# A butterfly fold split between the load phase and a phase fused with projection and norm, and each last norm chunk moved into attention

**Trace summary.** One profiled execution on the slowest core, in us unless ns is written; L12 is line 12 of the kernel. 1 busy time (PEld: TensorE's weight loads), 2 busy tenths in 40 slices (PEclk: granted clock), 3 DMA queues, 4 the chain that ended last, 5 costly groups with the idle time before them and its releaser, 6 DMA issues. The chain is left out here.

```text
span 2338.3 us, 30708 instructions
## 1 busy us (share of the span) xinstructions
PE 2110.3 (90%) x10652; PEld 1151.4 (49%) x10652; DVE 1374.7 (59%) x2688; ACT 1034.1 (44%) x1756; POOL 1361.9 (58%) x749
## 2 busy tenths in 40 slices
PE   7899999999696978999999997678998999989886
PEld 3444444454373744444444542345555555555544
DVE  5666666675397636666666752456465464655543
ACT  2344545545283314454445451344544545454341
POOL 1389999999101013899999994464435455453421
PEclk8999999999798989999999998889999999999998
DMA  2000000000400000000000004122102021110102
GB/s 91 1 5 10 10 6 10 10 10 10 145 1 0 28 0 1 5 10 5 10 10 10 10 10 169 51 68 55 28 27 64 19 69 49 37 36 18 37 1 72
DMA packets 55842, 70.60 MB, mean 30 GB/s; under 512 B 19860, under 2 KB 30745, under 8 KB 55449
## 3 DMA queue, kind: packets, MB, share of 16 engines
q1 hardware_dynamic: 52444, 67.20, 9.4%
q10 hardware_dynamic: 3260, 1.64, 0.2%
HBM read 39.32 MB, written 12.58 MB: 22 GB/s over the span
## 5 line engine op out<-in xcount | busy, mean ns | idle before, releaser
L517 POOL TENSOR_TENSOR att_psum_p<-att_probs,att_psum_p 128x1024 f32<-128x1024 f32 (+1 forms) x342 | 811.6, 2373 | 58.6 <-ACT att_probs L566 15.6
L619 DVE TENSOR_REDUCE att_mx<-att_ring 128x1 f32<-128x400 f32 (+1 forms) x1024 | 521.7, 568 | 264.3 <-PE att_ring L690 262.2
L566 ACT ACTIVATE att_probs<-att_st 128x1024 f32<-128x1024 f32 (+1 forms) x416 | 416.4, 1023 | 329.5 <-PE att_st L713 236.9
L731 PE MATMUL att_av<-att_probs,att_v 128*64 128x512 f32 (+1 forms) x1664 | 399.4, 604 | 0.0
L690 PE MATMUL att_ring<-att_k_hi,att_q_hi 64*128 64x400 f32 (+1 forms) x1024 | 271.4, 407 | 12.4 <-DVE att_mx L619 4.9
L1825 POOL TENSOR_TENSOR l_raw<-l_raw,l_rden 128x512 f32<-128x512 f32 x128 | 132.8, 1039 | 252.7 <-DVE l_rden L1783 252.7
L690 PEld LDWEIGHTS att_ring<-att_k_hi,att_q_hi 64*128 64x128 f32 x1024 | 146.8, 184 | 185.1 <-DVE att_mx L619 108.0
L713 PE MATMUL att_st<-att_q_hi,att_kd_hi 64*128 64x512 f32 (+1 forms) x832 | 199.0, 425 | 2.2 <-ACT att_v L558 1.4
L731 PEld LDWEIGHTS att_av<-att_probs,att_v 128*64 128x64 f32 (+1 forms) x1664 | 102.5, 136 | 191.7 <-issue 166.0
L1672 ACT ACTIVATE l_raw<-l_raw,l_low 128x256 f32<-128x256 f32 x256 | 127.9, 500 | 123.2 <-DVE l_low L1775 122.4
L713 PE MATMUL att_st<-att_q_lo,att_kd_hi 64*128 64x512 f32 (+1 forms) x832 | 182.0, 392 | 0.0
(11 more groups left out here) (229 smaller groups left out, 3554.1 us busy)
## 6 DMA issues: line engine op xcount, KB each, us to landing
l_t_sin<-l_raw SPq DMA_DIRECT2D x256, 64.0 KB, 2.0
o_scratch<-att_o_sb SPq DMA_DIRECT2D x32, 256.0 KB, 2.4
all_table<-in_c_rotary_dram SPq DMA_DIRECT2D x8, 1024.0 KB, 5.6
fold_o<-o_scratch SPq DMA_DIRECT2D x4, 1024.0 KB, 6.6
out_o<-o_scratch SPq DMA_DIRECT2D x4, 1024.0 KB, 9.9
all_wqkv<-in_L_ffn_wqkv_dram SPq DMA_DIRECT2D x2, 1536.0 KB, 9.3
l_w<-in_L_ffn_w_dram SPq DMA_DIRECT2D x2, 1364.0 KB, 6.7
load_xin<-in_x_dram SPq DMA_DIRECT2D x4, 512.0 KB, 6.9
```

The lines of the kernel that those rows point to most:

```text
L517: pool.tensor_tensor(psum_p[0:rows, g % 2, :, :], probs[0:rows, n % PBUFS, :, :], a[0:rows], ALU.add).then_inc(summed, 1)
L566: act.activation(probs[0:rows, n % PBUFS, :, :], st[0:rows, n % 2, :, :], ACT.Exp, scale=DH ** -0.5).then_inc(exped, 1)
L619: dve.reduce_max(mx[:, g % 2, 4 * h + u, t:t + 1], ring[:, (r + h) % RINGS, 0:MCOLS[t][1]], AX.X).then_inc(ring_read, 1)
L731: last = pe.matmul(av[halves[h], :], v[0:rows, kt, cols], probs[0:rows, n % PBUFS, h, :], start=kt == 0, stop=kt == KT - 1)
```

**Old kernel.**

| What | Value |
|---|---|
| Median of three runs | 2342.97 us |
| Profiled execution, its span | 2340.08 us, 2338.3 us |
| Mean granted clock of TensorE | 0.965 |
| Busy PE, DVE, ACT, POOL | 90%, 59%, 44%, 58% |
| Load phase | 0 to about 42.8 us |
| Attention 0 | 42.8 to about 605.3 us |
| Fold with output projection | 605.3 to about 711.6 us |
| Norm | 711.6 to about 741.2 us |
| Feed-forward | 741.2 to about 863.8 us |

**Task.**

```python
x = x + xattn(layernorm(x), ctx)         # 8 heads, 1601 keys; out @ Wo + bo
h = layernorm(x)
h = h @ W_exp + b_exp                    # 256 -> 1024
h = butterfly(h, up_weights, 1024) + up_bias      # 10 stages, each mixes i with i ^ 2**stage
h = gelu(h)
h = butterfly(h, down_weights, 1024)     # 10 stages
x = x + h @ W_con + b_con + down_bias    # 1024 -> 256
```

**Patch.** The fold's first half now runs in the load phase. The weights of stages 0 to 5 are loaded as pairs and spread over the partitions by products with one-hot matrices (`hot`), VectorE multiplies them up to a 128 x 64 pattern per tile (`grow`), and GpSimd applies stage 6 (`last_stage`). That gives each tile's seven stages as one 128 x 128 matrix. TensorE applies the up matrices to the transposed W_exp and transposes the down ones. The results (`exp_u`, `within_t`, the factors of the three stages across tiles and the biases) stay on chip through attention 0.

`mid_phase` replaces the fold and norm phases. It makes the 48 items across tiles, the output projection and the norm of all four chunks side by side, and its projection weights and first chunk of attention rows are already loaded by attention 0. The norm of the fourth chunk leaves the load phase and the feed-forward, and goes to the beginning of attention 0 and attention 1.

```diff
+def mid_phase(nc, a, ident, w_up, b_up, w_down, b_out, o_dram, o_first, o_w, fold, resid, hn, ones_mean, eps):
+        norm = Norm(s, resid, hn, ones_mean, eps, 1, (added, lambda c: DT * (c + 1)))
+        @block.tensor
...
+            def apply_down(n):
+                r = DOWN_OUT + n
+                pe.wait_ge(act_freed, r - 1)
+                pe.wait_ge(combined, UPS + DOWN_READY[n])
+                for j in range(2):
+                    t = 2 * n + j
+                    last = pe.matmul(ring[:, r % 2, j * D:(j + 1) * D], fold.within_t[:, t, :], con[1][:, t, :], start=True, stop=True)
+                last.then_inc(ring_full, 1)
+            out_product(0, 0)          # four products of 128x128 by 128x512 each
+            out_product(0, 1)
+            out_product(1, 0)
+            norm.mean(pe, 0)
+            out_product(1, 1)
+            out_product(2, 0)
+            norm.variance(pe, 0)
+            norm.mean(pe, 1)
+            out_product(2, 1)
+            turn_up()                  # transposes of the folded up weight
+            norm.variance(pe, 1)
+            norm.mean(pe, 2)
+            out_product(3, 0)
+            out_product(3, 1)
+            norm.variance(pe, 2)
+            norm.mean(pe, 3)
+            norm.variance(pe, 3)
+            for n in range(4):
+                apply_down(n)
+        @block.scalar
...
+            keep(7, 0)                 # scales of 8 tiles
+            keep(8, 0)
+            keep(9, 0)
+            norm.square(act, 0)
+            keep(9, 1, range(4))
+            norm.root(act, 0)
+            norm.square(act, 1)
+            keep(9, 1, range(4, HT0))
+            for n in range(4):
+                take(UP_OUT + n, w_up[:, k, half * CH:(half + 1) * CH])
+            norm.root(act, 1)
...
+        @block.vector
...
+            combine(7, 0)
+            combine(8, 0)
+            add(0)
+            combine(9, 0)
+            norm.centre(dve, 0)
+            add(1)
+            combine(9, 1, range(4))
+            norm.centre(dve, 1)
+            norm.invert(dve, 0)
+            add(2)
+            combine(9, 1, range(4, HT0))
+            norm.invert(dve, 1)
+            combine(8, 1, range(4))
+            norm.centre(dve, 2)
+            add(3)
+            combine(8, 1, range(4, HT0))
+            norm.centre(dve, 3)
+            combine(7, 1, range(4))
+            norm.invert(dve, 2)
+            combine(7, 1, range(4, HT0))
+            norm.invert(dve, 3)
 # load_phase
+            sp.dma_start(exp[:, :, :], a["L0_ffn_W_exp"].rearrange("(k p) h -> p k h", p=P)).then_inc(exp_in, 16)
+            sp.dma_start(hot[:, :, :, :], a["c_hot"]).then_inc(hot_in, 16)
+            for d, w in enumerate((up_w, down_w)):
+                for st in range(SPREAD):
...
+                    sp.dma_start(pairs[0:count, d, at:at + size].rearrange("h (t e) -> h t e", t=HT0),
+                                 w[st].rearrange("(t h l) i j -> h t (l i j)", t=HT0, h=count)).then_inc(pairs_in, 16)
+            for d, w in enumerate((up_w, down_w)):
+                sp.dma_start(last_pairs[:, d, :, :], w[SPREAD].rearrange("k i j -> k (i j)").unsqueeze(0).broadcast_to([P, HT0 * P // 2, 4])).then_inc(last_in, 16)
             load_attention_weights(sp, w_in, *weights)
...
+            def last_stage(d):         # GpSimd
...
+                for j in range(2):
+                    rows = slice(j * P // 2, (j + 1) * P // 2)
+                    pool.tensor_tensor(out[rows], factors[rows, :, :, :, j], before[rows], ALU.mult).then_inc(whole, 1)
+                    pool.wait_ge(whole, 2 * d + j + 1)
-            norm.scale_all(pool)
+            norm.scale(pool, 0)
+            norm.scale(pool, 1)
+            last_stage(0)
+            norm.scale(pool, 2)
+            last_stage(1)
...
+            for n in range(len(groups)):
+                turn(n)
+                if 7 <= n < 11:
+                    turn_exp(n - 7)
+                if n == 11:
+                    spread_weights(0)  # 12 products, 16 to 512 columns
+                if n == 13:
+                    spread_weights(1)
+            for t in range(HT0):
+                apply_up(t)
+            for n in range(2):
+                turn_down(n)
 # attention_order
+    out = first + v[1:3] + norm("mean") + m[:1] + v[3:4] + m[1:2] + norm("centre") + v[4:5] + norm("square") + m[2:4] + norm("variance") + m[4:5] + v[5:6]
+    out += norm("root") + m[5:7] + v[6:7] + m[7:9] + v[7:8] + m[9:11] + v[8:9] + m[11:13] + v[9:10] + m[13:14] + q + v[10:11] + m[14:]
+NORM_AT = {2 + 2 * i: [("recip", 0, i, 0)] for i in range(4)}
+NORM_AT[9] = [("scale", 0, 0, 0)]
 # butterfly_ffn_phase
-            norm.mean(pe, NCH - 1)
-            norm.variance(pe, NCH - 1)
...
-            norm.centre(dve, NCH - 1)
-            norm.invert(dve, NCH - 1)
...
-            norm.scale_all(pool)
+            norm.scale_all(pool, LATE)
```

More of the change, by code:

```diff
@@ L151, in invert, with scale, scale_all @@
         dve.reciprocal(self.rstd[:, c % 2, :], self.std[:, c % 2, :]).then_inc(self.rstd_done, 1)
[L153 to L172, removed]
-            norm.variance(pe, NCH - 1)
[L175 to L186, removed]
-            norm.invert(dve, NCH - 1)
-        @block.gpsimd
-        def _(pool):
-            norm.scale_all(pool)
+    def scale(self, pool, c):
+        pool.wait_ge(self.rstd_done, c + 1)
+        pool.wait_ge(self.squared, c + 1)
+        part = self.dst[:, :, self.chunk(c)]
+        pool.tensor_tensor(part, part, self.rstd[:, c % 2:c % 2 + 1, :].broadcast_to([P, DT, CH]),
+                           ALU.mult).then_inc(self.normed, 1)
+    def scale_all(self, pool, chunks=NCH):
+        for c in range(chunks):
+            self.scale(pool, c)
 def load_attention_weights(eng, done, w, wv_sb, wq, wk, wv):
@@ L213, in load_phase @@
         cin = s.sb("cin", [P, KT, 2 * P])
+        exp = s.sb("exp", [P, DT, HID0])
+        exp_t = s.sb("exp_t", [P, HT0, WD])
+        hot = s.sb("hot", [P // 2, SPREAD, 2, P])
+        pairs = s.sb("pairs", [P // 2, 2, sum(stage_columns(SPREAD - 1))])
+        last_pairs = s.sb("last_pairs", [P, 2, HT0 * P // 2, 4])
+        grown = s.sb("grown", [P, 2, 2, CH])
+        within = [s.sb(f"within{d}", [P, HT0, P]) for d in range(2)]
         tp = s.ps("tp", [P, 4, 4, P])
+        ring = s.ps("ring", [P, 2, CH])
         consts = s.sem("consts")
@@ new lines, in spread_weights @@
+            def spread_weights(d):
+                if d == 0:
+                    pe.wait_ge(hot_in, 16)
+                pe.wait_ge(pairs_in, 16 * 2 * SPREAD)
+                for st in range(SPREAD):
+                    count = P // 2 >> st
+                    at, size = stage_columns(st)
+                    factors = pairs[0:count, d, at:at + size].rearrange("h (n j) -> h n j", j=2)
+                    bank, col, n = stage_bank(st)
+                    if st in (0, SPREAD - 1):
+                        bank_free((DOWN_W if d else UP_W) + bank)
+                    for j in range(2):
+                        last = pe.matmul(ring[:, bank, col:col + n], hot[0:count, st, j, :], factors[:, :, j],
+                                         start=j == 0, stop=j == 1)
+                    if st >= SPREAD - 2:
+                        last.then_inc(ring_full, 1)
@@ new lines, in apply_up, with turn_down @@
+            def apply_up(t):
+                if t == 0:
+                    pe.wait_ge(whole, 2)
+                    pe.wait_ge(bias_in, 16)
+                    pe.wait_ge(act_freed, UP_W)
+                bank_free(UP + t)
+                pe.matmul(ring[:, t % 2, 0:WD], within[0][:, t, :], exp_t[:, t, :], start=True, stop=True).then_inc(ring_full, 1)
+            def turn_down(n):
+                if n == 0:
+                    pe.wait_ge(whole, 4)
+                bank_free(TURNED + n)
+                for j in range(4):
+                    last = pe.transpose(ring[:, n % 2, j * P:(j + 1) * P], within[1][:, 4 * n + j, :], ident[:, :])
+                last.then_inc(ring_full, 1)
@@ L344, in spread @@
         return out + left
-    v_halves = [("context", 0, n, half) for n in range(VPAIRS) for half in range(2)]
+    v = [("context", 0, n, half) for n in range(VPAIRS) for half in range(2)]
+    norm = lambda kind: [(kind, 0, 0, 0)]
+    m, q = maxima(0), query(1)
     first = units(0, 4)
     for u in (0, 2):
-        first += v_halves[:u // 2]
+        first += v[:u // 2]
         first += [("project", 0, u, 0), ("project", 0, u + 1, 0)]
@@ L651, in _ @@
                 r = slots.get(op)
+                if kind in ("mean", "variance"):
+                    if kind == "variance":
+                        pe.wait_ge(squared, 1)
+                    for k in range(DT):
+                        rows = resid[:, k, late] if kind == "mean" else psum_p[:, 0, k, :]
+                        last = pe.matmul(av[:, :], ones_mean[:, :], rows, start=k == 0, stop=k == DT - 1)
```

(110 more changed lines are left out.)

369 lines of the change are left out of this document (204 added, 165 removed).

**Outcome.** Change in run time: -2.8%.

The changed kernel took 2276.76 us (median of four runs, 2270.28 to 2281.61), the kernel before 2342.64 us beside it. The ratio is 0.972 with a 95% interval from 0.9693 to 0.9747: 66 us less. The two profiled executions have spans of 2338.3 and 2268.5 us; the one of the changed kernel was the fastest of its four runs (2270.28 us).

What follows compares the result with a forecast made beforehand. The prediction took chains between short phases to bound the kernel where the change acts. Middle -69, load phase +7, feed-forward tail -10 and attentions +10 gave -62 us, so 2281 us, range 2262 to 2304 us.

Steps and rivals of the forecast that it cites:

- bound by chains between short phases: Where the change acts: fold and norm take 106.3 + 29.6 = 136 us, and nothing else runs beside them.
- The middle phase: Replaces fold and norm: VectorE about 45 us, TensorE about 57 plus 6 us, in all about 67 us, removing 69 us.
- The tail of the feed-forward: End of the feed-forward, 17.8 us: loses its last centre, variance, reciprocal and scale, 10 us.
- The load phase: Start of the kernel, 42.8 us: loses one norm chunk, gains GpSimd passes, spreading products and small transfers; ends 7 us later.
- the term for the first half of the fold: In the load phase: four GpSimd passes, about 9 us, plus spreading products and small transfers without a price.
- GpSimd's passes over half the partitions: In the load phase: four added passes at the price of a scale, 2.35 us each, about 9 us.
- Each attention: Both attentions gain four products and a 2.35 us scale on GpSimd, busy 462 of 510 us; charged 5 us each.
- The way to the other side: Load phase held 40 us longer, attentions 15 us each, middle still 75 us: 2348 us; chance of slower 0.03.

**Why the prediction came out right, and where two of its steps were wrong.**

The prediction was 2281 us, in a range from 2262 to 2304 us, with a chance of 0.95 for faster; 2276.8 us was measured. Its sum was -69 us for the middle (fold, output projection and norm), +7 for the load phase, -10 for the feed-forward's tail and +10 for the two attentions. The phases of the traces gave -73.5, +16.3, -11.1 and about -1 us. Two terms were right within 5 us; two were wrong by 9 and 11 us in opposite directions and cancelled. That the sum came within 5 us of the median is in part luck.

- **The main cause, told outright.** The kernel got faster because the 112 items of stages 0 to 6 (each a permutation product on TensorE, a scaling on ScalarE and a combination on VectorE) became one 128 x 128 matrix per tile. With these items taken out of the kernel before, and nothing put in their place, it took 2286.2 us against 2343.3 us, and the middle fell from 140.6 to 81.3 us: the items cost 59 us. What replaced them costs 19.9 us in the load phase: with that compute left out, the changed kernel took 2253.2 us and its load phase 39.2 us instead of 59.1 us. The net, 39 of the 70 us between the two traces, is the largest part. The rest is 14 us in the middle phase from the fusion and the earlier loads, 11 us in the feed-forward and 4 us in the load phase, both of which lack a norm chunk, and 1 us elsewhere. The net comes from the form more than from the place: the same instructions in a phase of their own took 29.5 us and the kernel 2289.2 us, so the load phase hides at most 9.6 us of them.
- **What filled those 59 us.** The prediction called this part of the kernel bound by chains between short phases. In the item chain itself the profile shows no idle time of TensorE. The first line is a window of the kernel before: its length, the busy times of PE, PEld, DVE, ACT and POOL, the granted clock, the DMA share and GB/s. The second is a row of its timeline.

```profile
634.00:698.00 64.00, 64.00 (x256) 49.00 (x255) 51.87 (x119) 49.97 (x115) 0.00 (x0) 0.97 0.01 2
...
663.24 6.22 PE L1004 MATMUL fold_ring<-fold_x,fold_perm 128*128 128x257 f32 x28
```

TensorE was busy all 64.00 us, VectorE 51.87 us and ScalarE 49.97 us. The row holds fourteen permutation products (two records each) of at most 257 columns. They took 6.22 us, 0.44 us each or 1.7 ns per column. That is what the projection products took at the full clock, eight of 512 columns in 7.03 us in the changed kernel. All 112 at that price are an estimate of 50 us, and the projection products between them filled the rest. So the chain was as long as its products on TensorE, with VectorE and ScalarE nearly as full. No run took the permutation products away alone, so what the other two engines would need without them stays open.

- **The middle phase, expected at about 67 us for the 136 us of fold and norm: right in kind, priced too long.** It ran 61.5 us. The step priced all 48 fp32 products of TensorE from a row of eight that took 9.44 us, of which the first 4.5 us ran at a granted clock of 0.50 and the rest at 0.98. In the new phase eight took 7.03 us, and the granted clock of the whole phase was 0.92. So TensorE, priced at 63 us with its transposes, was busy 51.6 us; VectorE, priced at 45 us, was busy 47.8 us. That the engines hand over to each other held, with TensorE's sequence as the pace: with the projection's first inputs loaded only at the start of the phase, TensorE began 10.8 us late and the phase was 10.6 us longer (2285.2 us). The fusion of the norm itself is worth 8.7 us of phase; with the norm in a phase of its own the kernel took 2286.0 us. The Trainium skill, page "Perfetto Trace Analysis", section "Optimization Strategy", says that regimes with different most-contended engines can gain from being interleaved. The runs agree, with these 8.7 us for the norm beside the projection and the fold.
- **The tail of the feed-forward, expected 10 us shorter: right.** The feed-forward was 11.1 us shorter (111.6 against 122.7 us), and with the fourth norm chunk put back into it and into the load phase it took 122.6 us again.
- **The load phase, expected 7 us longer: wrong, it was 16.3 us.** The failed step is the term for the first half of the fold. It counted four GpSimd passes at the price of a scale, 9 us, and named the spreading products and small transfers without a price. The passes took 11.5 us. Above all the parts are a chain: from 30 us on, two rounds of spreading on TensorE and growing on VectorE, then the last stage, the products that apply the matrices and the transposes, each mostly waiting for the one before. This compute alone lengthens the phase; with every transfer kept and only the compute left out, the phase ended at 39.2 us. Much of the chain ran at the low level of the clock: from 35 to 55 us the granted clock was 0.50. The second round of spreading took 8.98 us in that stretch; the first, of as many products, took 5.22 us at 0.91.
- **GpSimd's passes over half the partitions, expected at 2.35 us each: mis-sized.** They took 2.84 us each, for 1024 elements per partition on 64 partitions, against 2.35 us for a scale's 1024 elements on 128 partitions. Half the partitions bought nothing. The passes also read one input with a stride and the other broadcast, and no run tells what of the 0.5 us is due to that. The Trainium skill, page "GPSIMD Engine Reference", section "Elementwise — side-by-side cycle accounting", gives about 2.6 cycles per element for such an operation at 1.2 GHz, which makes an estimate of 2.2 us for 1024 elements. The scale of 2.35 us is near it; the passes of 2.84 us are above it.
- **Each attention, expected 5 us longer: wrong, it was nothing that can be seen.** The failed step took it that GpSimd, busy 462 of 510 us, paces every stretch of the loop. The norm's scale was put into the first of 16 rounds, where GpSimd still had idle time. In the kernel before, it stood idle 4.71 us at the end of that round:

```profile
107.76 14.90 POOL L517 TENSOR_TENSOR att_psum_p<-att_probs,att_psum_p 128x1024 f32<-128x1024 f32 x6
127.36 2.35 POOL L517 TENSOR_TENSOR att_psum_p<-att_probs 128x1024 f32<-128x1024 f32 x1 [4.71 <-ACT att_probs L566]
```

After, with a scale of 2.39 us in the round, it still stood idle 2.80 us:

```profile
129.90 2.39 POOL L704 TENSOR_TENSOR ctx_hn<-ctx_hn,att_o_sb 128x1024 f32<-128x1024 f32 x1
132.25 7.37 POOL L698 TENSOR_TENSOR att_psum_p<-att_probs,att_psum_p 128x1024 f32<-128x1024 f32 x3
142.41 2.36 POOL L698 TENSOR_TENSOR att_psum_p<-att_probs 128x1024 f32<-128x1024 f32 x1 [2.80 <-ACT att_probs L760]
```

From GpSimd's first sum of that round to its first of the next, the time grew only from 35.41 to 36.18 us. The stretch ahead of it, with the four added products, even went from 49.12 to 47.17 us in attention 0 and from 49.71 to 48.96 us in attention 1, at a granted clock that rose from 0.92 to 1.00 and from 0.90 to 0.95. So part of what hides the cost is a higher clock, which the prediction had no term for. With the fourth norm chunk back in the load phase and the feed-forward, attention 0 took 557.9 us, against 556.8 us with the norm in it.

- **The way to the other side, the load phase 40 us longer, each attention 15 us longer and the middle phase still 75 us:** none came near, with 16.3 us, nothing and 61.5 us.
- **What stays open.** Moving the fourth norm chunks is worth 19 us by the phases of the two profiled executions and 10 us by the medians (2286.7 against 2276.8 us). The changed kernel's own four runs spread over 11 us. The three small edits (the norm in a phase of its own, the fourth norm chunks put back, the projection's first inputs not loaded ahead) raise the median by only 8 to 10 us each, and the interval of each ratio overlaps that of the changed kernel. So their sizes rest on the phases of single profiled executions. The fusion and the loading ahead do not add up: each undone alone costs 8.7 and 10.6 us of phase, and 14.2 us is all that lies between the middle of the changed kernel and that of the old kernel without its items.

**What to carry to other kernels.**

A linear chain of many small per-tile steps, each with a product on TensorE and work on two more engines, is worth turning into a matrix per tile before it is overlapped with anything: the form brought 30 us here and the hiding at most 10 us. Look first whether an engine is busy all through the chain; here TensorE was, so placing more TensorE work beside the chain could not have hidden it. When work is moved beside other work, price it as a chain from the moment its inputs are there, not as busy time: the first half's parts looked small in busy time and lengthened a phase by 20 us. And before charging added work to an engine that is busy nearly all the time, look at the very stretch where it is put; here the first round of the loop had room that the average hid.

**What the runs showed of the hardware that was not expected.**

TensorE's clock fell while the engine had work without a gap. In the changed kernel it was busy 7.90 of 7.90 us from 26.6 us on, at a granted clock of 1.00: first with a norm product and transposes, and from 30.25 us on with the one-hot products, on at most 64 rows and 16 to 512 columns. Within these products, between 34.5 and 35 us, the clock fell to 0.50, that is 1.2 GHz:

```profile
34.00:34.50 0.50, 0.50 (x2) 0.18 (x1) 0.25 (x1) 0.00 (x0) 0.00 (x0) 1.00 0.73 22
34.50:35.00 0.50, 0.50 (x2) 0.00 (x0) 0.00 (x0) 0.00 (x0) 0.00 (x0) 0.59 0.89 24
35.00:35.50 0.50, 0.50 (x2) 0.10 (x2) 0.00 (x0) 0.00 (x0) 0.00 (x0) 0.50 0.30 2
```

It stayed there until 55 us, through the second round, in which the engine was busy 8.96 of 9.00 us. With the first half in its own phase the two rounds took 15.6 us, TensorE busy for 15.59 us of them, at a granted clock of 0.59. What sets this was not tried in any run. In the middle phase the projection products of 512 columns on 128 rows began at 0.50 and had 0.99 from 4.4 us on: their first two took 3.75 us, the next two 2.35 us and the two after that 1.88 us.

The added transfers cost nothing that these runs show, although they filled the engines: 9.5 MB were moved in the first 62 us, and the DMA share was 1.00 for the first 30 us. Without the compute of the first half, and with all these transfers, the load phase ended 3.6 us earlier than before the change. TensorE waited 6.9 us for the rows of x in both.
